# A four-layer graph network on one core: stage ends by groups of blocks, one sweep from streamed one-hots, two tables made at once

**Profiler page.** One profiled execution on the slowest core, in us unless ns is written; L12 is line 12 of the kernel. 1 busy time (PEld: TensorE's weight loads), 2 busy tenths in 40 slices (PEclk: granted clock), 3 DMA queues, 4 the chain that ended last, 5 costly groups with the idle time before them and its releaser, 6 DMA issues. The chain is left out here.

```text
span 13154.5 us, 183875 instructions
## 1 busy us (share of the span) xinstructions
PE 8560.7 (65%) x47919; PEld 6757.0 (51%) x47919; DVE 8382.8 (64%) x30343; ACT 4694.8 (36%) x13637; POOL 9104.1 (69%) x9336
## 2 busy tenths in 40 slices
PE   3310073687788876877555355558999767767786
PEld 0000031677677766877444255556777545544554
DVE  9960031788744457777444532237999788887888
ACT  0000063444333324444000111125666456655665
POOL 5777777777666655776777467756888477756775
PEclk9999965777655556676555577779999856665656
DMA  0000052222254542222555344433333244434444
GB/s 17 2 2 18 8 199 102 58 55 55 68 119 118 118 100 57 54 53 52 133 132 132 76 126 132 132 86 100 88 88 88 71 134 134 135 110 133 136 133 116
DMA packets 634173, 1206.33 MB, mean 92 GB/s; under 512 B 208682, under 2 KB 319944, under 8 KB 632136
## 3 DMA queue, kind: packets, MB, share of 16 engines
q0 software_dynamic: 305600, 572.24, 20.0%
q1 hardware_dynamic: 327560, 622.33, 14.3%
HBM read 960.69 MB, written 233.16 MB: 91 GB/s over the span
## 5 line engine op out<-in xcount | busy, mean ns | idle before, releaser
L432 POOL DMA_INDIRECT WK<-tab,IDX x4640 | 4471.9, 964 | 1821.7 <-issue 1308.5
L1227 POOL DMA_INDIRECT B<-tab,IDX x1856 | 1759.5, 948 | 862.9 <-issue 503.5
L755 PE MATMUL PS<-WK 128*128 128x129 f32 x5568 | 1166.3, 373 | 574.7 <-ACT WK L973 499.0
L755 PEld LDWEIGHTS PS<-WK 128*128 128x128 f32 x5568 | 992.8, 268 | 779.8 <-ACT WK L973 549.0
L1246 DVE TENSOR_REDUCE WK<-PS 128x4 f32<-128x1024 f32 x928 | 1131.3, 1220 | 176.7 <-PE PS L1372 175.2
L1357 ACT ACTIVATE B<-B 128x33 f32<-128x33 f32 x5568 | 1211.2, 308 | 7.9
L432 POOL DMA_INDIRECT H<-tab,IDX x928 | 898.2, 968 | 347.0 <-issue 257.7
L342 POOL DMA_INDIRECT recd<-B x831 | 847.7, 1020 | 338.1 <-issue 271.3
L674 ACT ACTIVATE WK<-WK 128x128 f32<-128x128 f32 x1856 | 592.9, 390 | 1236.5 <-DMA WK<-tab,IDX 1207.5
L342 POOL DMA_INDIRECT recd<-REC,B x831 | 832.6, 1002 | 273.4 <-issue 273.4
L1405 PEld LDWEIGHTS PS<-B,H 128*128 128x128 f32 x3712 | 817.8, 329 | 282.9 <-issue 282.9
(11 more groups left out here) (383 smaller groups left out, 20141.9 us busy)
## 6 DMA issues: line engine op xcount, KB each, us to landing
H<-onehots SPq DMA_DIRECT2D x232, 768.0 KB
onehots<-B SPq DMA_DIRECT2D x232, 384.0 KB
B<-onehots SPq DMA_DIRECT2D x232, 384.0 KB
WK<-onehots SPq DMA_DIRECT2D x232, 384.0 KB
WK<-tab,IDX POOLq DMA_INDIRECT x4640
onehots<-WK SPq DMA_DIRECT2D x232, 256.0 KB
onehots<-B SPq DMA_DIRECT2D x232, 128.0 KB
B<-tab,IDX POOLq DMA_INDIRECT x1856
```

The source lines that it names most:

```text
L432: po.indirect_dma_start(out=G[:, g % n, k, :], out_offset=None, in_=table, in_offset=bass.IndirectOffsetOnAxis(ap=IDX[:, idx, t:t + 1], ax ...
L755: mm = pe.matmul(AG(r, k // 2), OH[:, r, k, :], R[:, r % 2, k, 0:129], start=k % 2 == 0, stop=k % 2 == 1)
L1227: po.indirect_dma_start(out=eG[:, g % 4, k, :], out_offset=None, in_=tab[TW3], in_offset=bass.IndirectOffsetOnAxis(ap=IDX[:, o, t:t + 1], ...
```

**Timings so far.**

- time, median of 3 runs: 13170.52 us (13159.20 to 13171.45)
- the profiled execution's own time: 13156.32 us
- its span: 13154.5 us
- busy: TensorE matmul / VectorE / ScalarE / GpSimd: 65% / 64% / 36% / 69%
- mean granted TensorE clock: 0.712
- indirect-DMA gathers of four-tile turns, the largest group (L432, 4640): 4471.9 us

**Task.**

```python
edge_index = jnp.stack([src, dst])
h = jnp.maximum(_layernorm(x, axis=-1), 0.0)
x = x + _L0_gnn_ref(h, edge_index, edge_weight, ...)   # hypergraph attention, 2 layers:
#   m1 -> segment_sum by dst -> m2 -> segment_sum by src -> + bias -> layernorm -> tanh(out + x)
h = jnp.maximum(_layernorm(x, axis=-1), 0.0)
x = x + _L1_gnn_ref(h, edge_index, ...)    # relu(x[row] W1a + x[col] W1b) summed by dst, then an MLP
h = jnp.maximum(_layernorm(x, axis=-1), 0.0)
x = x + _L2_gnn_ref(h, src, dst, ...)      # gelu MLP per edge, layernorm, sigmoid gate, summed by dst
h = jnp.maximum(_layernorm(x, axis=-1), 0.0)
x = x + _L3_gnn_ref(h, edge_index, ...)    # 4-head attention forward and backward, averaged
```

**Modification.** Layer 0's end: after the moments of all blocks, scaling, tanh, the addition to x and, in the first pass, the next pass's projection and table rows follow each other group by group, without a barrier between them; ScalarE takes two thirds of the groups' scaling, the addition of beta is done once ahead of the last scatter, and GpSimd clears the accumulators. The norms ahead of layers 1, 2 and 3 are also applied by group, inside the projection. In b the one-hot is turned as bfloat16 (the high halves of its float32 values against a bfloat16 identity), and the node value that is spread is split into three bfloat16 parts. Layer 2's sweep loads both one-hot forms from DRAM (written at the start of the program), ScalarE widens the turned one to float32, and GpSimd takes the power of two turns at once. Layer 3 makes the tables of both halves together; GpSimd gathers on for the second half without a barrier, the accumulators' start values are read back from its table, both biases are added while the tables are made, and the result is finished and stored in four parts.

The norms by group (`norm_ac` now norms one group of four blocks; `normed` waits for one), and the TensorE part of the first scatter-back, `b_pe`:

```diff
-        def stats_ve(ve, T, n):
+        def moments_ve(ve, T):
...
+        def scale_ve(ve, n):
+            ve.wait_ge(s_rstd, n)
             ve.scalar_tensor_tensor(NMN, MVN[:, :, 0], -1.0, RSN, ALU.mult, ALU.mult).then_inc(s_scale, 1)
...
+        def norm_ac(ac, k, i):
+
             ac.wait_ge(s_scale, k)
-            for b in range(NB):
+            b0, n = GROUPS[i]
+            for b in range(b0, b0 + n):
                 last = ac.activation(H[:, b, :], X[:, b, :], ACT.Relu, bias=NMN[:, b:b + 1], scale=RSN[:, b:b + 1])
             last.then_inc(s_normed, 1)
+
+        def normed(eng, k, i):
+            eng.wait_ge(s_normed, NGR * (k - 1) + i + 1)
...
-                    pe.wait_ge(S.ot, at.ot + g + 1)
+                    pe.wait_ge(s_kt, CREDIT + NG + g + 1)
                     pe.wait_ge(S.p2, at.p2 + g - 1)
                     for k in range(4):
-                        mm = pe.matmul(PS[:, 2 + r % 2, k:k + 1], bOT[:, r % 2, 128 * k:128 * k + 128],
-                                       B2[:, bass.ds(v[k // 2], 1)], start=True, stop=True)
+                        for i in range(3):
+                            mm = pe.matmul(PS[:, 2 + r % 2, k:k + 1], bTBt[r % 4][:, 128 * k:128 * k + 128],
+                                           BP[:, bass.ds(v[k // 2] * 3 + i, 1)], start=i == 0, stop=i == 2)
                     mm.then_inc(S.sv, 1)
                 if f := turn(j, u, 1):
-                    turn_pe(pe, at, *f, bOH, f[1] % 2, 2)
+                    g, r = f
+                    pe.wait_ge(S.oh, at.oh + g + 1)
+                    pe.wait_ge(s_kt, CREDIT + NG + g - 1)
+                    for k in range(4):
+                        mm = pe.matmul(PS[:, r % 2, 128 * k:128 * k + 128], bOHb[:, r, k, :], identb, start=True, stop=True)
+                    mm.then_inc(S.pt, 1)
```

Layer 2's sweep: `d_po`, the new `d_sp`, and what leaves VectorE, ScalarE and TensorE:

```diff
-                if j >= 6:
+                if j >= 7 and j % 2 == 1:
+
                     g = j - 6
+                    c = slice(g % 4 - 1, g % 4 + 1)
                     po.wait_ge(S.mv, at.mv + g + 1)
-                    po.wait_ge(S.r, at.r + g - 1)
-                    po.tensor_tensor(dRS[:, g % 2, :], dVE[:, g % 2, :], dPW, ALU.pow).then_inc(S.rs, 1)
+                    po.wait_ge(S.gw, at.gw + g - 3)
+                    po.tensor_tensor(dRS[:, c, :], dVE[:, c, :], dPW, ALU.pow).then_inc(S.rs, 2)
                 if j < NG:
                     po.wait_ge(S.z, at.z + j - 3)
...
+        def d_sp(sp, p):
+            at, ring = raised_before(p)
+            for j in range(NG + 7):
+                if j < NG:
+                    sp.wait_ge(S.ot, at.ot + j - 3)
+                    sp.dma_start(dSTt[:, j % 4, :], oht[0][j, :, 0:256].bitcast(BF16)).then_inc(s_kd[j % 4], 16)
+                if j >= 7:
+                    g = j - 7
+                    sp.wait_ge(S.ag, at.ag + g - 3)
+                    sp.dma_start(dOH[:, g % 4, :, :].rearrange("p k n -> p (k n)"),
+                                 oht[0][g, :, 256:768]).then_inc(s_st[g % 4], 16)
+
...
-                    ve.tensor_scalar(dVE[:, qz, :], dMV[:, qz, :, 1], EPS, None, ALU.add).then_inc(S.mv, 1)
-                if f:
-                    onehot_ve(ve, at, 0, *f, dOH)
+                    ve.wait_ge(S.rs, at.rs + gz - 2 - rz % 2)
...
-                    turned_ac(ac, at, *f, dOT, 0)
-                if f := turn(j, u, 7):
+                    g, r = f
+                    streamed(ac, p, g, r)
...
-                if f := turn(j, u, 1):
-                    turn_pe(pe, at, *f, dOH, 0, 1)
-                if f := turn(j, u, 8):
+                if f := turn(j, u, 9):
+                    landed_oh(pe, *f)
```

Layer 0's end (`rows0_ve` makes the next table's rows of one group):

```diff
+        def rows0_ve(ve, l, i):
+
+            b0, n = GROUPS[i]
+            ve.wait_ge(s_pr, N0 * l + NF + i + 1)
+            P = wide(2 + 2 * ((NF + i) % 2), n, 129)
+            if i >= 4:
+                stored(ve, l, i - 4)
+            ve.tensor_copy(TS0[i % 4][:, 0:n, 0:129], P)
+            ve.tensor_copy(NV[:, b0:b0 + n, 0], P[:, :, 128]).then_inc(s_ts, 1)
...
-            own(ve, "ve", ve.tensor_tensor(A, A, rep(bia, NB), ALU.add))
-            stats_ve(ve, ACC, 2 + l)
-            own(ve, "ve", ve.tensor_tensor(A, A, per(MVN[:, :, 0]), ALU.subtract))
-            own(ve, "ve", ve.tensor_tensor(A, A, per(RSN), ALU.mult))
-            own(ve, "ve", ve.tensor_tensor(A, A, rep(gam, NB), ALU.mult))
-            own(ve, "ve", ve.tensor_tensor(A, A, rep(bet, NB), ALU.add))
-            ve.tensor_tensor(A, A, H[:, :, :], ALU.add).then_inc(s_pre, 1)
-            if l == 1:
-                ve.wait_ge(s_act, 2)
-                own(ve, "ve", ve.tensor_tensor(X[:, :, :], X[:, :, :], H[:, :, :], ALU.add))
-                norm_ve(ve, 4, 2)
+            own(ve, "ve", ve.tensor_tensor(A, A, rep(bia[l], NB), ALU.add))
+            moments_ve(ve, ACC)
+            if l == 0:
+                weights0_ve(ve, 1)
+            ve.wait_ge(s_rstd, 2 + l)
+            ve.scalar_tensor_tensor(NMN, MVN[:, :, 0], -1.0, RSN, ALU.mult, ALU.mult).then_inc(s_lns, 1)
+            for t in range(NGR + 3):
+                if f := staged(t, 0):
+
+                    i, b0, n = f
+                    G = A[:, b0:b0 + n, :]
+                    each = lambda v: v.unsqueeze(2).broadcast_to([128, n, 128])
+                    if i % 3 == 2:
+                        own(ve, "ve", ve.tensor_tensor(G, G, each(MVN[:, b0:b0 + n, 0]), ALU.subtract))
+                        own(ve, "ve", ve.tensor_tensor(G, G, each(RSN[:, b0:b0 + n]), ALU.mult))
+                    else:
+                        ve.wait_ge(s_nrm, NRM_AT + (NGR - NGR // 3) * l + i - i // 3 + 1)
+                    own(ve, "ve", ve.tensor_tensor(G, G, rep(gam[l], n), ALU.mult))
+                    ve.tensor_tensor(G, G, H[:, b0:b0 + n, :], ALU.add).then_inc(s_pre, 1)
+                if l == 1 and (f := staged(t, 2)):
+                    i, b0, n = f
+                    ve.wait_ge(s_act, NGR + i + 1)
+                    last = ve.tensor_tensor(X[:, b0:b0 + n, :], X[:, b0:b0 + n, :], H[:, b0:b0 + n, :], ALU.add)
+                if l == 0 and (f := staged(t, 3)):
+                    rows0_ve(ve, 1, f[0])
+            if l == 0:
+                start0_ve(ve, 1)
+            else:
+                own(ve, "ve", last)
 
         def l0_end_ac(ac, l):
-            ac.wait_ge(s_pre, l + 1)
-            ac.activation(H[:, :, :], A, ACT.Tanh).then_inc(s_act, 1)
-            if l == 1:
-                ac.wait_ge(s_act, 2)
-                norm_ac(ac, 2)
+            if l == 0:
+                weights0_ac(ac, 1)
+                for t in range(NF):
+                    turned0_ac(ac, 1, t)
+            for t in range(NGR + 3):
+                if (f := staged(t, 0)) and f[0] % 3 != 2:
+                    i, b0, n = f
+                    ac.wait_ge(s_lns, LNS_AT + l + 1)
+                    for b in range(b0, b0 + n):
+                        last = ac.activation(A[:, b, :], A[:, b, :], ACT.Identity, bias=NMN[:, b:b + 1], scale=RSN[:, b:b + 1])
+                    last.then_inc(s_nrm, 1)
+                if f := staged(t, 1):
+                    i, b0, n = f
+                    ac.wait_ge(s_pre, NGR * l + i + 1)
+                    ac.activation(H[:, b0:b0 + n, :], A[:, b0:b0 + n, :], ACT.Tanh).then_inc(s_act, 1)
+                if l == 0 and staged(t, 2):
+                    turned0_ac(ac, 1, NF + t - 2)
 
         def l0_end_po(po, l):
             stats_po(po, 2 + l)
-            if l == 1:
-                stats_po(po, 4)
+            if l == 0:
+                po.wait_ge(s_act, NGR)
+                po.memset(flat(ACC[:, :, :]), 0.0)
```

Layer 1 begins by group (layers 2 and 3 in the same way):

```diff
+                    normed(pe, 2, i)
                     turn4(pe, i % 2, lambda k: H[:, b0 + k, :], n).then_inc(s_tr1, 1)
...
-            for t in range(NGR + 1):
+            for t in range(NGR + 2):
                 if f := staged(t, 0):
+                    norm_ac(ac, 2, f[0])
+                if f := staged(t, 1):
...
         def l1_ve(ve):
+            moments_ve(ve, X)
             ve.memset(flat(ACC[:, :, :]), 0.0)
+            scale_ve(ve, 4)
```

Layer 3: the tables of both halves by group, the end of a half by four parts, what stands between the halves, the store:

```diff
+                L = PS[:, 6 + i % 2, 0:16 * n].rearrange("p (b d c) -> p b d c", d=2, c=8)
+                es, q, part = T[:, :, :, 132:136], Q8[:, 0:n, :, :], lambda k: Tb[:, :, :, 272 + 4 * k:276 + 4 * k]
+                own(ve, "ve", ve.tensor_copy(es, L[:, :, :, 0:4]))
+                own(ve, "ve", ve.tensor_copy(part(0), es))
+                own(ve, "ve", ve.tensor_tensor(q, es, part(0), ALU.subtract))
+                ve.tensor_copy(SF3[:, b0:b0 + n, :], L[:, :, 0, :])
+                own(ve, "ve", ve.tensor_copy(part(1), q))
+                ve.tensor_copy(SF3n[:, b0:b0 + n, :], L[:, :, 1, :])
+                ve.wait_ge(s_ta3, i + 1)
+                ve.tensor_copy(ACC[:, b0:b0 + n, 0:132], T[:, :, 0, 0:132])
+                ve.tensor_tensor(part(2), q, part(1), ALU.subtract).then_inc(s_ts3, 1)
+                ve.tensor_tensor(X[:, b0:b0 + n, :], X[:, b0:b0 + n, :], rep(bo[0], n), ALU.add)
```

(110 more changed lines are left out.)

519 lines of the change are left out of this document (271 added, 248 removed).

**Effect.** The edit saved 2.3% of the run time.

| | before | after |
|---|---|---|
| median of 8 runs | 13169.02 us | 12862.17 us (12859.89 to 12882.91) |
| ratio | | 0.9771, 95% interval 0.976 to 0.9781 |
| the profiled execution's own time | 13156.32 us | 12881.09 us |
| its span | 13154.5 us | 12879.3 us |
| mean granted TensorE clock | 0.712 | 0.703 |

The medians are 307 us apart.

A forecast was written before the change was run, and what follows sets the result against it. The prediction took stages to add up, each with its own limit (TensorE, then GpSimd, in the first scatter-back; GpSimd in layer 2): 139 + 47 + 171 = 357 us off 13170.5, about 12815 us, range 12700 to 12940.

The forecast's parts named there:

- the pace of layer 0's first scatter-back: Layer 0's first scatter-back: bfloat16 unbinds TensorE, one-hot stores limit GpSimd; 5.80 to 5.2 us a turn, -139 us.
- Layer 2's sweep: Layer 2's sweep: GpSimd is full at 6.03 us a turn; only paired powers help, giving 5.82, -47 us.
- The way to slower: Layer 2's sweep: less busy TensorE drops from clock 1.00 to 0.65, 420 us more, kernel near 13280; slower: 0.05.
- The joints: Stages between sweeps and the last store: group-by-group work and ready tables shorten GpSimd's waits, -171 us in all.
- layer 0's two ends: Ends of layer 0's two passes: norm, tanh and table following group by group give -35 and -30 us.
- layer 1's end: Joint after layer 1's sweep: norm, tanh and table following group by group give -35 us.
- Ahead of layer 3: Joint before layer 3: -15 us, less because its joined tables mean more work per group.
- Between its halves: Between layer 3's two halves: the second half finds its table made, -43 us.
- the other sweeps: Layer 0's gathering passes and second scatter-back: no term in the prediction, forecast change 0.

**Why the prediction held, and which term of it was mis-sized.**

The forecast was 12815 us, with 12700 to 12940 around it; the kernel took 12862 us. The direction and the order of the terms were right. One large term was too big and rested on a wrong reason, and one effect was not foreseen at all. That the total came as near as 47 us is in part luck. The two sweeps were forecast 52 and 8 us too well and 35 us lost in other sweeps were not foreseen; 15 us more in the joints, and medians that lie 32 us further apart than the two traced executions, made up for half of it.

**The main cause of the gain** is that two sweeps and the joints between sweeps were each shortened at what bounded them: 87 us in layer 0's first scatter-back, 39 in layer 2's sweep, 186 in the joints and at the end; 35 were given back in layer 0's other sweeps. The first is shown by a run with the float32 turn and products alone put back (12955.27 us, 93 over; that sweep back at 1334.0 us, the end behind it at 104.0 instead of 93.1), the second by a run with the powers made singly again (that sweep 1420.6 us instead of 1356.9). Of the 186 us in the joints, runs undid some 35; the rest is read stage by stage from the traces before and after, without a run that undoes it.

**The failed step: the pace of layer 0's first scatter-back.** I said that once TensorE stops binding, GpSimd's pace is next, that stores of the one-hots would keep it from layer 1's 4.94 us a turn, and took 5.2: -139 us. The first half was right: TensorE fell from 87 to 63 us of 100 and GpSimd waited 9 us in 1100 for another engine. The stores held nothing; the one-hot that would have waited for them waited 0.9 us in 1100. The turn took 5.37 us because the gathers themselves became longer, 1.037 us on average against 0.961 before, and the sweep gained 87 us. Before, GpSimd mostly began a turn when VectorE's product of rows and weights ended, so gathers seldom met it: 9 of 832 began under it. Set free, GpSimd runs at its own pace and begins gathers at any moment, also under VectorE's product (166 of 820) and one-hot, and such a gather ends only 0.8 us after that operation's end: up to 1.46 us instead of 0.94. With that product moved to ScalarE the mean gather fell to 0.979 us, the sweep to 1190.0 us, and the whole kernel to 12805.45. Of the 52 us that the term was too big, 232 x (5.37 - 5.20) = 39 are this. The other 12 or so are the old pace, taken as 5.80 us from 69 gathers in a window of 100 us; the whole sweep gives 1332.5 / 232 = 5.74.

**Layer 2's sweep: right, for the reason given.** I said that GpSimd is full there, that what leaves VectorE and TensorE buys nothing by itself, and that 8 values of a power take 1.68 us. It was 1.675, and the sweep lost 39 us of the 47 forecast; the idle time before a gather, taken as unchanged at 0.277 us, was 0.290. With single powers and everything else kept the sweep took 1420.6 us, 25 more than before the change, with 51 gathers over 1.05 us where there had been 2. So the relief of VectorE and TensorE by itself cost time in this kernel, and the paired powers more than made up for it.

**The way to slower did not come.** It had TensorE lose its clock in layer 2 when less busy. TensorE went from 94.80 to 86.06 us of 100 there, and the granted clock stayed at 1.00.

**The joints: right in sum, -186 against -171, with the reason right in part.** I put the gain of layer 0's two ends down to norm, tanh and table following each other by group. (In each norm GpSimd takes a power, which gives the scale; it marks the place below.)

At the first end 46 us were gained. 11 of them belong to the first scatter-back ahead of it: with its float32 turn put back that end took 104.0 us instead of 93.1, all in the wait ahead of the power. Another 11 are the overlap of norm and tanh: with the groups kept but every tanh held until the last norm, it took 103.7. The other 25 lie between the tanh and the first gather, 25 us in that run and 50 before the change. There tanh, projection and table rows follow each other by group, a part of the projection runs earlier, GpSimd does the clearing, and a barrier is gone; which of these gave how much was not separated.

At the second end, where layer 1's tables are made too, 35 us were gained. The overlap of norm and tanh was worth 1 (148.0 us against 147.2). 14 lie ahead of the power of layer 1's norm, among them the addition of beta, one VectorE pass of 6.69 us; 22 lie behind it, where one pass of 18.94 us, the norm of all blocks, stood ahead of the projection and now only the first groups' 3.18. At layer 1's end all 30 us (35 forecast) lie behind the power as well: from it to the first gather 97.5 us became 67.5, with the same norm by group. There the reason given fits, though no run undid it.

Ahead of layer 3 the gain was 6 us, not 15. Between its halves it was 57, not 43: with GpSimd made to meet the others there again, VectorE's pause was 50.1 us instead of 38.1, so 12 of the 57 are the gathers that run ahead, and 45 are the table, the bias and what else is done earlier.

**What was left out: the other sweeps.** The gathering passes of layer 0 are the same code in both kernels, its second scatter-back all but the same, and they were 35 us longer after. Longer gathers account for it in the trace: over 928 gathers, 0.963 to 0.973 us makes 10, 0.988 to 1.008 makes 19, and 0.962 to 0.968 makes 6. The second gathering pass ran 1195.3 to 1219.5 us among the kernels whose code of it did not differ, longer with more long gathers (89 to 118 of 928). Why the gathers meet VectorE more often in one kernel than in another was not settled. Nor is it known how much of the 35 us holds for a median execution: the traced executions are 275 us apart, the medians 307.

**What to carry to other kernels.**

When a bound is taken off one engine, price the next one by how it runs once it no longer waits: an engine that was held in step by a neighbour may start to collide with it. An engine's own pace is not a constant to be read in one stage and used in another; read the mean duration of its instructions beside what the other engines do in that stage. And when the limit is GpSimd, taking work off GpSimd counts, and so does taking off VectorE an operation with two SBUF inputs that collides with gathers, while relief of TensorE stops counting as soon as it no longer holds GpSimd.

**What the runs showed of the hardware that I had not expected.**

A gather issued by GpSimd is held up by a VectorE operation with two inputs in SBUF. Here the product and the one-hot (128x512 float32, 0.693 us) did it: a gather that began 0.1 us into one took 1.38 us on average, 0.2 in 1.32, 0.3 in 1.20, 0.4 in 1.10, 0.5 in 1.01, and from 0.6 on 0.95, which is also what a gather took that had begun ahead of the operation. So a held gather ends about 0.8 us after the operation does. VectorE's operation took 0.692 us whether it began beside a gather or not. In layer 1's sweep VectorE's wide addition reads one input from PSUM (0.692 us): 89 of the 928 gathers there began under it, and none of the 928 was longer than 1.05 us; with one-hots added to that sweep, 109 were. The Trainium skill, page "SBUF — State Buffer", section "Who interferes with whom", states that a VectorE instruction with two SBUF inputs contends with a GpSimd instruction that reads SBUF, and that one with at most one SBUF input, outside the 2-port modes, doesn't. These traces agree, with 220 long gathers of 820 in layer 0's first scatter-back and none of 928 in layer 1's sweep; a gather here takes its row numbers from SBUF. The same section infers that such a `tensor_tensor` does not hold up the making of descriptors for GpSimd's DMAs. The indirect gathers here were held, 1.36 against 0.94 us; whether in reading the row numbers or in making descriptors, no run here tells apart.

A power by GpSimd grows with its values: 1.04 to 1.06 us for 4 a partition, 1.675 for 8, 8.21 for 49.
